# Matmuls of the feed-forward and the q/k projection alternate between accumulators

### What does this kernel compute?

```python
xq, xk, xv = x @ wq.T, x @ wk.T, x @ wv.T          # rotary on xq, xk
probs = softmax(where(causal, xq @ xk.T * scale, -1e30))
x = layernorm(x + (probs @ xv) @ wo.T)
nx = x * rsqrt(mean(x * x) + 1e-5) * ln_w
g, u = nx @ gate_w.T, nx @ up_w.T
x = layernorm(x + (silu(g) * u) @ down_w.T)
```

### Which lines change?

For each of the three uses the loops are turned inside out, so that two matmuls that follow one another write different accumulators. gate_up issues gate and up in turns and first waits for the parts of both weights and for both banks to be free; both results end with the last pair. The three passes of down go over the four token tiles, except in the very last down. The two halves of a q/k projection group are issued in turns. Numbers, sizes and operands of the matmuls stay, as does the order of addition within an accumulator.

```diff
--- before.py
+++ after.py
@@ -1130,15 +1130,18 @@
                     use = n * 8 + j * 4 + g
                     w = g // 2
                     pe.wait_ge(proj_free, use + 1)
-                    for half in range(2):
-                        cols = slice((g % 2 * 2 + half) * P, (g % 2 * 2 + half + 1) * P)
-                        for k in range(KT):
-                            if g % 2 == 0 and half == 0:
-                                pe.wait_ge(w_lo_done, w * KT + k + 1)
-                            if g == 0 and half == 0:
-                                pe.wait_ge(x_lo_done, n * 8 + j * 4 + k + 1)
-                            mm = product(proj_ps[g % 2][half], (w_hi[w][:, k, cols], w_lo[w][:, k, cols]),
-                                         (x_hi[j][:, k, :], x_lo[j][:, k, :]), k == 0, k == KT - 1)
+                    weights, rows = (w_hi[w], w_lo[w]), (x_hi[j], x_lo[j])
+                    for k in range(KT):
+                        if g % 2 == 0:
+                            pe.wait_ge(w_lo_done, w * KT + k + 1)
+                        if g == 0:
+                            pe.wait_ge(x_lo_done, n * 8 + j * 4 + k + 1)
+                        for pair, (a_, b_) in enumerate(PAIRS):
+                            for half in range(2):
+                                cols = slice((g % 2 * 2 + half) * P, (g % 2 * 2 + half + 1) * P)
+                                mm = nc.tensor.matmul(proj_ps[g % 2][half], weights[a_][:, k, cols], rows[b_][:, k, :],
+                                                      start=k == 0 and pair == 0,
+                                                      stop=k == KT - 1 and pair == len(PAIRS) - 1)
                     mm.then_inc(proj_done, 1)
 
             def project_v(n, j, s, ks=range(KT)):
@@ -1315,17 +1318,20 @@
 
             def gate_up(n, i, r):
                 done = n * FFN_STEPS + i
-                for which, (hi, lo, to, ready, used) in enumerate((
-                        (g_hi[r], g_lo[r], gate_ps, gate_done, silu_done),
-                        (u_hi[r], u_lo[r], up_ps, up_done, hid_done))):
-                    pe.wait_ge(gu_lo_done, done * 2 + which + 1)
-                    at_least(pe, used, done)
-                    for k in range(KT):
-                        if isinstance(i, int) and i == 0 and which == 0:
-                            pe.wait_ge(nx_lo_done, n * KT + k + 1)
-                        mm = product(to, (hi[:, k, :], lo[:, k, :]),
-                                     (nx_hi[n % 2][:, k, :], nx_lo[n % 2][:, k, :]), k == 0, k == KT - 1)
-                    mm.then_inc(ready, 1)
+                gate, up = (g_hi[r], g_lo[r]), (u_hi[r], u_lo[r])
+                nx = nx_hi[n % 2], nx_lo[n % 2]
+                pe.wait_ge(gu_lo_done, done * 2 + 2)
+                at_least(pe, silu_done, done)
+                at_least(pe, hid_done, done)
+                for k in range(KT):
+                    if isinstance(i, int) and i == 0:
+                        pe.wait_ge(nx_lo_done, n * KT + k + 1)
+                    for pair, (a_, b_) in enumerate(PAIRS):
+                        start, stop = k == 0 and pair == 0, k == KT - 1 and pair == len(PAIRS) - 1
+                        gate_mm = nc.tensor.matmul(gate_ps, gate[a_][:, k, :], nx[b_][:, k, :], start=start, stop=stop)
+                        up_mm = nc.tensor.matmul(up_ps, up[a_][:, k, :], nx[b_][:, k, :], start=start, stop=stop)
+                gate_mm.then_inc(gate_done, 1)
+                up_mm.then_inc(up_done, 1)
 
             def down(n, i, r, first=False, last=False):
                 done = n * FFN_STEPS + i
@@ -1333,14 +1339,18 @@
                 pe.wait_ge(d_lo_done, done + 1)
                 if first:
                     at_least(pe, sum2_done, n * ST)
-                for s in range(ST):
-                    rows = slice(s * P, (s + 1) * P)
-                    mm = product(y_ps[s], (h_hi[r][:, rows], h_lo[r][:, rows]), (d_hi[r][:], d_lo[r][:]),
-                                 first, last)
-                    if n == NBLK - 1 and last:
-                        mm.then_inc(down_done, 1)
-                if not (n == NBLK - 1 and last):
-                    mm.then_inc(down_done, 1)
+                left, right = (h_hi[r], h_lo[r]), (d_hi[r], d_lo[r])
+                if n == NBLK - 1 and last:
+                    for s in range(ST):
+                        rows = slice(s * P, (s + 1) * P)
+                        product(y_ps[s], (left[0][:, rows], left[1][:, rows]), (right[0][:], right[1][:]),
+                                first, last).then_inc(down_done, 1)
+                    return
+                for pair, (a_, b_) in enumerate(PAIRS):
+                    for s in range(ST):
+                        mm = nc.tensor.matmul(y_ps[s], left[a_][:, s * P:(s + 1) * P], right[b_][:],
+                                              start=first and pair == 0, stop=last and pair == len(PAIRS) - 1)
+                mm.then_inc(down_done, 1)
 
             def ffn_step(n, i, r):
                 gate_up(n, i, r)
```

### What did one profiled run look like?

One profiled execution on the slowest core, in us unless ns is written; L12 is line 12 of the kernel. 1 busy time (PEld: TensorE's weight loads), 2 busy tenths in 40 slices (PEclk: granted clock), 3 DMA queues, 4 the chain that ended last, 5 costly groups with the idle time before them and its releaser, 6 DMA issues.

```text
span 1143.8 us, 22836 instructions
## 1 busy us (share of the span) xinstructions
PE 1100.1 (96%) x8224; PEld 758.9 (66%) x8224; DVE 785.0 (69%) x1873; ACT 513.1 (45%) x919; POOL 110.6 (10%) x211
## 2 busy tenths in 40 slices
PE   7999879999999999999989899999999999999996
PEld 5788634455555555555445788888888788888885
DVE  6555576599999999999973655647565655646444
ACT  4223104577777777777774431232313232222220
POOL 1225410000000000000000001000010001000001
PEclk9999965599999999999999999999999999999999
DMA  7686654334433444334664300012001020001000
GB/s 259 219 258 221 190 149 118 79 78 94 87 77 77 84 91 90 77 77 87 176 189 153 108 22 1 1 56 83 9 1 56 1 92 1 1 1 38 0 0 37
DMA packets 60310, 98.20 MB, mean 86 GB/s; under 512 B 9536, under 2 KB 26432, under 8 KB 60224
## 3 DMA queue, kind: packets, MB, share of 16 engines
q1 hardware_dynamic: 60224, 97.02, 31.5%
HBM read 58.46 MB, written 38.01 MB: 84 GB/s over the span
## 4 chain that ended last, share of the span: by engine, by line
PE 86%; DVE 6%; DMA 3%; SPq 2%; issue 1%; ACT 1%; POOL 1%; POOLq 0%; DVEq 0%; ACTq 0%
PE psum L1122 51%; PE psum L1221 14%; PE psum L1175 10%; PE psum L1189 8%; PE psum L1198 2%; SPq L400 1%; DVE psum L907 1%; DMA qk_parts<-rot_lo 1%; DVE row_max L903 1%; DMA q_st<-m_turn 1%; DMA sum_recip<-recip 1%; PE psum L1312 1%; DVE res L1016 1%; DVE x_lo L835 0%; DMA x_raw<-xT 0%
## 5 line engine op out<-in xcount | busy, mean ns | idle before, releaser
L734 ACT ACTIVATE probs<-psum 128x512 f32<-128x512 f32 x576 | 312.6, 595 | 142.9 <-PE psum L1198 83.4
L907 DVE CUSTOM_DVE_ANT_0 psum<-psum,later 128x128 f32<-128x128 f32 (+3 forms) x512 | 238.8, 518 | 48.9 <-PE psum L1175 46.3
L1221 PE MATMUL psum<-probs,v_pair 128*32 128x256 f32 (+1 forms) x2816 | 206.8, 365 | 0.5 <-ACT o_sb L746 0.5
L1175 PE MATMUL psum<-k_st,q_st 48*128 48x512 f32 (+3 forms) x768 | 166.7, 452 | 8.9 <-DVE row_max L907 5.1
L903 DVE TENSOR_REDUCE row_max<-psum 128x2 f32<-128x1024 f32 x128 | 152.6, 1213 | 6.0 <-PE psum L1175 5.1
L1189 PE MATMUL psum<-q_st,k_st 50*128 50x512 f32 (+3 forms) x768 | 150.4, 409 | 4.7 <-DMA q_st<-m_turn 3.3
L999 DVE TENSOR_TENSOR hid<-psum,hid 128x512 f32<-128x512 f32 x56 | 38.7, 690 | 151.8 <-PE psum L1122 151.8
L1175 PEld LDWEIGHTS psum<-k_st,q_st 48*128 48x128 f32 x768 | 74.2, 196 | 103.0 <-issue 53.3
L785 ACT ACTIVATE hid<-psum 128x512 f32<-128x512 f32 x56 | 33.5, 598 | 206.2 <-PE psum L1122 188.4
L1221 PEld LDWEIGHTS psum<-probs,v_pair 128*32 128x32 f32 x2816 | 69.4, 111 | 55.6 <-issue 19.6
L1189 PEld LDWEIGHTS psum<-q_st,k_st 50*128 50x128 f32 x768 | 76.3, 195 | 39.8 <-ACT probs L734 26.1
(11 more groups left out here) (109 smaller groups left out, 1566.0 us busy)
## 6 DMA issues: line engine op xcount, KB each, us to landing
qk_parts<-rot_hi SPq DMA_DIRECT2D x32, 512.0 KB, 5.1
q_st<-qk_parts SPq DMA_DIRECT2D x64, 192.0 KB, 4.4
k_st<-qk_parts SPq DMA_DIRECT2D x64, 192.0 KB, 4.7
qk_parts<-rot_lo SPq DMA_DIRECT2D x16, 512.0 KB, 5.6
attn_raw<-o_sb SPq DMA_DIRECT2D x64, 128.0 KB, 2.5
q_st<-m_turn SPq DMA_DIRECT2D x256, 2.0 KB
recip<-sum_recip SPq DMA_DIRECT2D x16, 256.0 KB
attn<-attn_raw SPq DMA_DIRECT2D x16, 256.0 KB
```

The costliest lines, as they stand in the source:

```text
L734: nc.scalar.activation(probs[:, n, :], st_ps[n % ST_RING], ACT.Exp, scale=SCALE)\
L907: ins = nc.vector.tensor_tensor_reduce(scores[:, h, 0:w], scores[:, h, 0:w], later[:, BLK - w:], 1.0, 2 * MASKED, ALU.add, ALU.max, own[:, ...
L1175: mm = nc.tensor.matmul(to[:, h, 0:w], q_st[s][rows, qb * P:(qb + 1) * P], k_st[s][rows, c * BLK:c * BLK + w], start=True, stop=True)
L1221: mm = nc.tensor.matmul(o_ps[rows:rows + 2 * HD, cols:cols + count * P].rearrange("r (q x) -> r q x", x=P), v_pair[j % 2][:, kb, h, :], we ...
```

### What were the times without the change?

| | before |
|---|---|
| median of 3 runs | 1138.88 us (1133.78 to 1151.06) |
| profiled execution: own time, span of its trace | 1145.63 us, 1143.8 us |
| TensorE busy | 1100.1 us (96%) |
| VectorE busy | 785.0 us (69%) |
| ScalarE busy | 513.1 us (45%) |
| share of `product`'s matmuls (L1122) in the chain of waits | 51% |
| TensorE busy in 700 to 860 us of the span | 159.45 of 160 us |
| mean of one ScalarE silu (L785), 56 of them | 598 ns |
| mean of one VectorE product of silu and up (L999), 56 of them | 690 ns |

### What was expected?

TensorE was taken to bound the kernel where the change acts in the feed-forward. Waits of +8.6 and +1.5 us, less about 2 us twice, summed to about +6 us: 1,144 us, between 1,131 and 1,157; within 2%: 0.85.

### Faster or slower?

The edit cost 1.4% of the run time.

| | before | after |
|---|---|---|
| median | 1142.55 us (1133.78 to 1151.06, 4 runs) | 1158.28 us (1150.19 to 1165.33, 4 runs) |
| ratio after to before, 95% interval | | 1.0142 (1.0088 to 1.0197) |
| profiled execution: own time, span | 1145.63 us, 1143.8 us | 1154.0 us, 1152.2 us |
| TensorE busy | 1100.1 us (96%) | 1100.0 us (95%) |
| from the first gate matmul to the end of the span | 508.3 us | 524.3 us |

The kernel became 1.4% slower, about 16 us.

What follows compares the result with a forecast made beforehand.

Steps and rivals of the forecast that it cites:

- Alternating the accumulator gains nothing by itself: Down product: the step to another accumulator takes 0.23 us, as within one, so nothing was taken for alternating 2,800 times.
- The rival: Repeated writes to one accumulator delay matmuls; down from 0.227 to 0.213 us, about 1,112 us; faster by over 2%: 0.09.
- The waits at the three passages between token blocks: Between token blocks all of gate_up waits for VectorE's product, 3.4 us against 0.55 idle: 2.9 us more each, +8.6 us.
- Plus 1.5 us at the first block: First block, no down between the first two gate_ups: silu and product show there, +1.5 us.
- Minus 2 us twice: First gate_up and first projection group: six instead of fifteen matmuls behind the last arriving part, about -2 us each.
- In a plain step this fits with about 1 us to spare: Plain feed-forward step: silu (0.60) and product (0.69) fit within the 2.7 us down between two gate_ups.

### Why was the prediction wrong?

The kernel was forecast at 1,144 us, 5 us slower than the 1138.88 us known then, and came out at 1158.28 us, 1.4% slower than before. The direction and the waits behind it were right. The sum missed the clock, and it took credit for a saving that did not come. Of the 14.3 us between forecast and outcome 3.7 us are neither: they lie in the base, since the kernel before had a median of 1138.88 us in three runs and 1142.55 us in four.

- **Alternating the accumulator gains nothing by itself: right.** The prediction read this from a down product of before, where the step to another accumulator takes the same 0.23 us as the step within one. In 80 us of undisturbed feed-forward 353 matmuls start in the kernel after, and 353 did before. The rival, a pitch of 0.213 us and 1,112 us in all, falls with it; its count of 2,800 alternating matmuls was too high, as 2,388 alternate, which would have made its gain 33 us instead of 38.
- **The waits at the three passages between token blocks, forecast at 2.9 us each: right in mechanism and size.** gate now waits for the same product of VectorE as up, and VectorE does four residual sums first. A passage is counted here from the first matmul of a block's last down to that of the next block's first down. With the waits kept but filled with matmuls whose results nobody reads, it takes 11.64 us against 8.99 us before: 2.65 us each, 8.0 us in all.
- **The clock: missing from the sum. This is the step that failed.** The sum valued a wait at its own length and put what the clock does behind it at nothing. TensorE stood still for 3.3 us, and behind that its granted clock was 0.5, 1.2 GHz, for some 8 to 14 matmuls at a pitch of 0.43 us instead of 0.23. That costs 1.65 to 2.75 us a passage, 6.1 us in the profiled execution (14.0 less three times 2.65), about three quarters on top of the waits. Filling the waits with 42 useless matmuls brought the passages from 13.29, 13.29 and 14.40 us to 11.6 us, with the granted clock at 1.00 in them. The Trainium skill ("TensorE: Matmul & The Clock Gate", "What's actually happening") says that a monitor of the engine's activity lets through either half or all of the clock's pulses, and that it doesn't start afresh with the kernel, so that the place of a change varies. The traces fit this: pitches of 0.43 or of 0.23 us with single ones in between where the clock changes, and the same wait of 3.3 us was followed by half clock in three of three passages of the changed kernel and in one of three of the kernel before with just the three passage steps alternating. The trace of before had a hint: its first gate matmuls of the feed-forward, behind two waits of 2.30 and 1.13 us, start 0.57 and 0.43 us apart (635.49, 636.06, 636.49 us).
- **Plus 1.5 us at the first block, where no down stands between the first two gate_ups: right.** Measured 1.5 us, 1.28 us of it as a wait.
- **Minus 2 us twice, from fewer matmuls behind the last part that arrives: wrong.** In the first gate_up of before the last low part of the input is finished at 637.34 us and the first matmul that reads it starts at 638.28 us, so no matmul waited for it and none could be saved. In the projection, which waits for the low parts of x (x_lo) from VectorE, 1.4 us were saved at first: from the last x_lo part to the end of the first group it took 2.1 to 2.5 us with the new order and 3.7 to 3.8 us with the old one, in three profiles each. They did not reach attention. TensorE came earlier to a wait for ScalarE's copy of v, stood 1.86 to 2.17 us there instead of 1.46 us, and half clock followed for about eight matmuls in three profiles of three (old order: none of three). Attention began 0.7 us later, counted from the last x_lo part, and not 2 us earlier. So the clock is missing from this term too.
- **"In a plain step this fits with about 1 us to spare": right, but not in the step behind a passage.** In the changed kernel the product is finished 1.4 us before the next plain gate starts. With only the three passage steps put back in their old order, the step behind each takes 9.5 us instead of the 8.25 us of before, since VectorE's product is 1.1 us late for gate. In the changed kernel these waits are hidden behind the larger ones.

The main cause of the measured outcome: gate, which needs nothing of VectorE's product of silu and up, was made to wait for it together with up. At three passages this leaves TensorE without work for 3.3 us (before: 0.55 us), which costs 8.0 us, and in the profiled execution its clock fell behind all three of these waits, which costs another 6.1 us. 14.0 of the 16.0 us that the feed-forward grew lie in these passages. Alternating three of the 56 steps alone made the kernel before 0.98% slower (0.61% to 1.35%); putting these three back in the changed kernel left 0.45% (-0.14% to 1.05%), which fits the 5.8 us (0.5%) of small waits that its trace still has.

What stays open: why the clock fell behind one wait of 3.3 us and not behind another of the same length, and whether the order of the projection has a part in the length of the half clock early in attention, since no run changed the projection alone.

### What carries over to other kernels?

Two accumulations that are issued in turns share the later of their two inputs and the later of their two free banks, and both end last: before merging them, look at the few passages where the one has work while the other waits, and not at the plain step. Value a wait that opens on a busy TensorE at its length plus what the clock may take behind it (here 1.6 to 2.75 us behind four of six waits of 3.3 us). A saving ahead of another wait can make that wait longer and cost more than it gave, as in the projection here. Useless matmuls in such a wait are a cheap test of what the clock costs. Whether another accumulator is quicker can be read beforehand wherever the kernel already changes it.

### What did the runs show of the hardware?

- A float32r matmul of 128 x 128 by 512 columns starts every 0.427 us at half clock, which is 512 columns at 1.2 GHz, but every 0.2268 us at full clock, 13 ns over 512 columns at 2.4 GHz (0.2133 us), whether the accumulator changes or not. The Trainium skill ("TensorE: Matmul & The Clock Gate", "Back-to-back issue gap") has columns over clock at the low level and 2.5 ns more than that for an isolated matmul at the high one; the first agrees, the second is 11 ns less than measured here, and here the measurement stands. What the 11 ns are stays open.
- Idle time of TensorE between dense matmuls and what the clock did behind it, over the six profiles. In the feed-forward: 0.55 us, full clock six times of six; 1.1 to 1.3 us, full six of six; 1.8 us, half clock once in three; 3.3 us, half clock four times in six; 3.3 us filled with matmuls, full three of three. In the projection: 1.46 us, full three of three; 1.86 to 2.17 us, half clock three of three. That it fell after as little as 1.8 us, and did not always after 3.3 us, was unexpected.
- The same kernel varies by 21 us from run to run (1131.8 to 1153.1 us), and the slower runs have the lower mean clock; in the six profiles the half clock early in attention ended between about 199 and 225 us (worked out from the granted clock). A change of 10 us is seen clearly only in the stretch where it acts; ten runs beside 25 leave an interval of about 0.4 to 0.6% to either side.
